# A transformer block on eight cores: interleaved score operands, products two steps at a time, and a reordered start and end

## What was changed

The rows of a score operand are interleaved: each group of four rows holds three parts of one dimension and one extra row, so 16 groups make 64 rows of a head and 128 rows of a pair. The DRAM copies put the part first; a store of one part is one DMA in place of two, a group's keys are loaded by three DMAs in place of four, and a group of query heads by six in place of four. The extra rows are written to DRAM once (`kept`) and each key buffer gets all 32 of them by one DMA. Loop products are issued two steps together after every odd step. For a maximum both main matmuls come ahead of the additions of the mask. Two chunks of the projection are issued inside the last steps but one group. VectorE makes high and low of the first weight column and of the third FFN chunk, and normalizes one tile of x; ScalarE normalizes one tile ahead of the FFN. TensorE multiplies zeros between the first transposes.

```diff
-PARTS = 3 * D
-ROWS = PARTS + 4
+ROWS = 4 * D
-ITEM_OUT = 16 * 2 * 2
+ITEM_OUT = 16 * 2
+WARM = (3, 3, 0, 2)
+BY_VECTOR = EARLY
...
-BESIDE_V = [[], [], [], [], [], M0[0:1], M0[1:2], M0[2:3], M0[3:4], M0[4:5], M0[5:6], M1[0:1], [("turn", 0)] + M1[1:2], M1[2:4], M1[4:5], M1[5:6]]
+BESIDE_V = [[], [], [], [], [], M0[0:1], M0[1:2], M0[2:3], M0[3:4], M0[4:5], M0[5:6] + M1[0:1], M1[1:2], [("turn", 0)] + M1[2:3], M1[3:4], M1[4:5], M1[5:6]]
...
-        k_parts = dram("k_parts", [H, 2, D, T])
-        q_parts = dram("q_parts", [H, 2, D, QW])
+        k_parts = dram("k_parts", [2, H, D, T])
+        q_parts = dram("q_parts", [2, H, D, QW])
+        kept = dram("kept", [2 * D, T])
...
             def store_parts(i):
...
-                    for half in range(2):
-                        sp.dma_start(to[g * HT:(g + 1) * HT, part, HALF * half:HALF * (half + 1), b * BLK:b * BLK + n],
-                                     src[:, i % 2, half, 0:n].bitcast(F32)).then_inc(parts_out[i], 16)
+                    sp.dma_start(to[part, g * HT:(g + 1) * HT].rearrange("h (w z) t -> (h w) z t", z=2)[:, :, b * BLK:b * BLK + n],
+                                 src[:, i % 2, :, 0:n].bitcast(F32)).then_inc(parts_out[i], 16)
...
             def load_k(n):
...
-                for s in range(2):
-                    load_parts(k_op[n % NBUF][s * ROWS:s * ROWS + PARTS], src[n, s], 0, k_in[n % NBUF])
+                for r, part in enumerate((0, 1, 0)):
+                    src = k_parts[part, SUB * n:SUB * (n + 1)].rearrange("(p s) d t -> (s d) p t", s=2)
+                    sp.dma_start(k_op[n % NBUF][r::4].bitcast(F32), src).then_inc(k_in[n % NBUF], 16)
...
             def extra_rows_k(buf, done):
-                for s in range(2):
-                    sp.dma_start(k_op[buf][s * ROWS + PARTS:(s + 1) * ROWS].bitcast(F32),
-                                 over(extra[:, 0:T].bitcast(F32), PAIRS, 1)).then_inc(done, 16)
+                sp.dma_start(k_op[buf][3::4].bitcast(F32), over(kept, PAIRS, 1)).then_inc(done, 16)
...
-            for i in range(1, 4):
+            for i in range(4):
                 store_parts(i)
-            for i, item in enumerate(ITEMS):
-                if item[1] == 0:
-                    sp.wait_ge(parts_out[i], ITEM_OUT)
+            for i in (0, 2):
+                sp.wait_ge(parts_out[i], ITEM_OUT)
+            load_k(0)
+            sp.wait_ge(parts_out[3], ITEM_OUT)
             load_q(0)
-            load_k(0)
+            store_parts(4)
             load_k(1)
-            for i in range(4, len(ITEMS)):
-                store_parts(i)
+            store_parts(5)
...
         (VectorE, ahead of xT_low_of)
+            for part, at in enumerate(halves):
+                dve.wait_ge(w_high_first, part + 1)
+                nc.vector.tensor_tensor(wqk_l[:, 0, at], wqk_raw[:, 0, at], wqk_h[:, 0, at].bitcast(F32), op=ALU.subtract).then_inc(w_low_first, 1)
...
         (VectorE, in the loop)
+                    if (n, u) == (NSUB - 1, 2):
+                        dve.wait_ge(f_in[BY_VECTOR], 16)
+                        nc.vector.tensor_copy(w_h[BY_VECTOR][:], w_raw[BY_VECTOR][:]).then_inc(f_high_dve, 1)
+                        weights_low(BY_VECTOR)
...
         (ScalarE, ahead of the FFN)
+            act.wait_ge(x2_shift, 1)
+            act.activation(yq[:, 0], x1[:, 0], ACT.Identity, bias=o_nm[:, 0:1], scale=o_rs[:, 0:1]).then_inc(x2_norm_first, 1)
...
         (TensorE, transposes)
+                    if b == 0:
+                        keep_warm(ps_qk[:, 1, 0], WARM[t])
...
         (TensorE, put, what == "max")
-                    for b in range(2):
+                    for b, s, t, half in blocks:
-                        if own:
-                            last = nc.tensor.matmul(to[:, OWN[t] % TT * P:(OWN[t] % TT + 1) * P], ident_b[:], above[:], start=False, stop=True)
+                    for b, s, t, half in blocks:
+                        if OWN[t] // TT == half:
+                            own = slice(OWN[t] % TT * P, (OWN[t] % TT + 1) * P)
+                            last = nc.tensor.matmul(ps_m[:, e % 2, b, own], ident_b[:], above[:], start=False, stop=True)
...
                 for pair in range(PAIRS):
+                    if n == NSUB - 2 and pair:
+                        project_beside(u)
                     scores(n, u, pair)
-                if small and w >= LAG:
-                    product(w - LAG)
                 for entry in maxima_of(n + 2)[u:u + 1]:
                     put(entry)
-                if not small and w >= LAG:
+                if w % 2 and w > LAG:
+                    product(w - LAG - 1)
                     product(w - LAG)
```

More of the change, by code:

```diff
@@ L366, in _ @@
                 load_x(t)
-            load_wqk(0)
+            for part in range(2):
+                at = slice(part * CC // 2, (part + 1) * CC // 2)
+                sp.dma_start(wqk_raw[:, 0, at], wqk[:, 0, at]).then_inc(w_first_in[part], 16)
+            load_wqk(1)
+            sp.dma_start(extra_raw[:], extras).then_inc(extras_in, 16)
             for t in range(TT, SLOTS):
                 load_x(t)
-            load_wqk(1)
             sp.dma_start(table[:], tables).then_inc(tables_in, 16)
@@ L379, in _ @@
             sp.wait_ge(extras_round, 1)
+            for s in range(2):
+                sp.dma_start(kept[D * s:D * (s + 1)], extra[:, 0:T].bitcast(F32)).then_inc(extras_kept, 16)
             sp.wait_ge(q_zero, 3)
             for s in range(2):
-                sp.dma_start(q_op[s * ROWS + PARTS:(s + 1) * ROWS, s].bitcast(F32),
-                             over(extra[:, T:T + QW].bitcast(F32), H // 2, 1)).then_inc(extras_out, 16)
-            store_parts(0)
+                sp.dma_start(q_op[s * ROWS + 11:(s + 1) * ROWS:4, s].bitcast(F32)[0:2],
+                             over(extra[2:4, T:T + QW].bitcast(F32), H // 2, 1)).then_inc(extras_out, 16)
+            sp.wait_ge(extras_kept, 32)
             sp.wait_ge(xT_ps, 2 * CC)
@@ L463, in _, with rotate @@
                 scale_and_shift(t)
-            w_low_of(0)
+            w_low_of(1)
+            for t in range(TT, SLOTS):
+                scale_and_shift(t)
+            pool.memset(extra[:].bitcast(F32), 0.0).then_inc(extra_zero, 1)
+            def rotate(i):
+                s, n = i % 2, half_rows(i)[2]
+                r = rotated(i)
+                pool.wait_ge(roped, 2 * i + 1)
+                pool.tensor_tensor(r[:, 0], rope_t[:, s, 0, 0:n], rope_t[:, s, 1, 0:n], op=ALU.subtract).then_inc(rot, 1)
+                pool.wait_ge(roped, 2 * i + 2)
+                pool.tensor_tensor(r[:, 1], rope_t[:, s, 2, 0:n], rope_t[:, s, 3, 0:n], op=ALU.add).then_inc(rot, 1)
+            w_low_of(2)
+            rotate(0)
+            rotate(1)
+            w_low_of(3)
+            for i in range(2, len(ITEMS)):
+                rotate(i)
             pool.memset(head_of[:], 1.0).then_inc(prep, 1)
@@ L521, in _ @@
                 inverse_deviation(o_var, o_ve, o_rs, o_rstd, t)
-            for t in range(TILES):
-                inverse_deviation(x2_var, o_ve, o_rs, x2_rstd, t)
-            pool.wait_ge(x2_low, TILES)
+            inverse_deviation(x2_var, o_ve, o_rs, x2_rstd, 0)
+            pool.wait_ge(x2_rstd, 1)
+            pool.tensor_scalar(o_nm[:, 0:1], o_mv[:, 0, 0:1], -1.0, o_rs[:, 0:1], ALU.mult, ALU.mult).then_inc(x2_shift, 1)
+            inverse_deviation(x2_var, o_ve, o_rs, x2_rstd, 1)
+            pool.wait_ge(x2_low, TILES + 1)
             for f in range(3, NF, 2):
@@ L558, in _ @@
             act.activation(q_op[:, :, ZERO[1]:ZERO[2]], zeros, ACT.Copy).then_inc(q_zero, 1)
-            for t in range(TT):
+            for t in range(TT - 1):
                 normalize(t)
@@ L580, in _ @@
             act.wait_ge(a_low, 1)
-            act.activation(a8_l[:], over(a_l[:], 8, 2), ACT.Copy).then_inc(a8_ready, 1)
+            act.activation(a8_l[:], over(a_l, 8, 2), ACT.Copy).then_inc(a8_ready, 1)
             for i in range(2, len(ITEMS)):
@@ L636, in _ @@
                         act.activation(prob[:, w % NPROB, pair], ps_s[:, (y - 1) % NS], ACT.Exp, scale=D ** -0.5).then_inc(s_exp, 1)
-                    if u == LAG - 1 and n:
-                        take_y(n - 1, ALL)
+                        if (u, pair) == (LAG, 0) and n:
+                            take_y(n - 1, ALL)
                 if n == 0:
@@ L705, in _ @@
                 norm_stats(t)
-            dve.wait_ge(wqk_in[0], 16)
-            nc.vector.tensor_copy(wqk_h[:, 0], wqk_raw[:, 0]).then_inc(w_high_first, 1)
+            last = TT - 1
+            dve.wait_ge(x_rstd, TT)
+            nc.vector.tensor_scalar(xs[:, last], xs[:, last], meanvar[:, last, 0:1], rstd[:, last:last + 1],
+                                    ALU.subtract, ALU.mult).then_inc(x_norm_last, 1)
+            halves = [slice(part * CC // 2, (part + 1) * CC // 2) for part in range(2)]
+            for part, at in enumerate(halves):
+                dve.wait_ge(w_first_in[part], 16)
```

(99 more changed lines are left out.)

153 lines of the change are left out of this document (72 added, 81 removed).

## The computation

```python
def attn(x):                     # 32 heads of 16
    q, k, v = split(x @ w_attn.T)
    q, k = rope(q), rope(k)
    y = softmax(causal(q @ k.T / sqrt(16))) @ v
    ak, av = (adapter @ w_attn.T)[k, v]        # 10 prefix rows
    y += gating * softmax(q @ ak.T / sqrt(512)) @ av
    return y @ w_proj.T
def ffn(x):                      # 512 -> 1376 -> 512
    return (silu(x @ W_gate.T) * (x @ W_up.T)) @ W_down.T
x = x + layernorm(attn(layernorm(x)))
return x + layernorm(ffn(layernorm(x)))
```

## The kernel as it stood

| | before |
|---|---|
| median of 3 runs | 250.56 us (249.52 to 251.05) |
| profiled execution, its own time | 249.18 us |
| its span on the slowest core (4) | 247.5 us; cores 242.1 to 247.5 |
| PE / DVE / ACT / POOL busy | 92% / 61% / 49% / 30% |
| mean granted TensorE clock, core 4 | 0.972 |
| q1 DMA: packets, MB, share of 16 engines | 13712, 30.65, 45.8% |

### Profiler output for the unedited kernel

How to read it: one execution, slowest core, us unless ns; L and a number is a source line. 1 busy time by engine, 2 the same in 40 slices (tenths; PEclk the granted TensorE clock), 3 DMA queues, 4 the chain that set the end, 5 groups by cost and what they waited for, 6 DMA issues and landing times.

```text
span 247.5 us, 4196 instructions; the slowest of 8 cores (242.1 to 247.5 us)
## 1 busy us (share of the span) xinstructions
PE 227.2 (92%) x1599; PEld 160.7 (65%) x1600; DVE 151.0 (61%) x245; ACT 120.3 (49%) x193; POOL 73.9 (30%) x84
## 2 busy tenths in 40 slices
PE   5896999987399999999999999999998899999991
PEld 1464888756277776555555555545674879999990
DVE  7584597754039767768687778735158276435435
ACT  5746661023101324696776565578654654611112
POOL 8599767430000000112720521112203735500002
PEclk9997999999859999999999999999999799999999
DMA  6998035776988936092933410034049900000002
GB/s 160 225 359 281 3 52 154 210 224 142 204 303 159 178 69 244 4 209 76 226 76 58 104 29 0 4 127 132 0 148 314 408 26 0 3 0 0 4 0 85
DMA packets 13732, 30.92 MB, mean 125 GB/s; under 512 B 2380, under 2 KB 5708, under 8 KB 13584
## 3 DMA queue, kind: packets, MB, share of 16 engines
q1 hardware_dynamic: 13712, 30.65, 45.8%
HBM read 24.42 MB, written 5.77 MB: 122 GB/s over the span
## 4 chain that ended last, share of the span: by engine, by line
PE 66%; DMA 11%; SPq 7%; POOL 4%; DVE 4%; ACT 3%; issue 2%; POOLq 0%; DVEq 0%; ACTq 0%
PE ps_gu L1156 12%; PE ps_m L1000 11%; PE ps_s L1031 10%; PE ps_y L1060 10%; PE ps_t L944 6%; PE ps_d L1165 6%; SPq L325 4%; DMA k_op<-k_parts 4%; DMA k_parts<-part_l 3%; DMA wqk_raw<-in_wqk 3%; PE ps_m L1113 2%; POOL wqk_l L458 2%; PE ps_m L1003 2%; PE ps_qk L934 1%; PE ps_m L1011 1%
## 5 line engine op out<-in xcount | busy, mean ns | idle before, releaser
L636 ACT ACTIVATE prob<-ps_s 128x512 f32<-128x512 f32 x96 | 52.0, 597 | 22.6 <-PE ps_s L1031 21.6
L771 DVE TENSOR_REDUCE neg<-ps_m 128x1 f32<-128x1024 f32 x32 | 38.7, 1220 | 17.9 <-PE ps_m L1003 17.7
L508 POOL TENSOR_SCALAR_AFFINE_SELECT prob<-prob 128x512 f32<-128x512 f32 x16 | 10.2, 640 | 105.6 <-ACT prob L636 105.6
L1000 PE MATMUL ps_m<-k_op,q_op 104*128 104x512 f32 x96 | 34.2, 431 | 3.9 <-DMA k_op<-k_parts 3.9
L1031 PE MATMUL ps_s<-q_op,k_op 104*128 104x256 f32 (+1 forms) x128 | 34.7, 372 | 0.0
L1060 PE MATMUL ps_y<-prob,v 128*17 128x128 f32 (+1 forms) x480 | 28.0, 327 | 0.4 <-ACT y_sb L621 0.2
L1000 PEld LDWEIGHTS ps_m<-k_op,q_op 104*128 104x128 f32 x96 | 17.6, 193 | 11.5 <-issue 4.7
L768 DVE TENSOR_REDUCE neg<-ps_m 128x2 f32<-128x1024 f32 x16 | 19.6, 1226 | 8.1 <-PE ps_m L1003 8.1
L1031 PEld LDWEIGHTS ps_s<-q_op,k_op 104*128 104x128 f32 x128 | 18.5, 191 | 5.2 <-ACT prob L636 3.0
L453 POOL TENSOR_TENSOR w_l<-w_raw,w_h 128x1536 fp32r<-128x1536 f32 x5 | 17.4, 3499 | 11.2 <-ACT w_h L554 8.4
L889 DVE TENSOR_TENSOR hf<-sl,ps_gu 128x256 f32<-128x256 f32 x11 | 4.6, 419 | 19.3 <-PE ps_gu L1156 19.3
(11 more groups left out here) (159 smaller groups left out, 433.0 us busy)
## 6 DMA issues: line engine op xcount, KB each, us to landing
w_raw<-in_w_ffn SPq DMA_DIRECT2D x11, 768.0 KB, 7.5
k_op<-k_parts SPq DMA_DIRECT2D x16, 256.0 KB, 4.9
xs<-in_x SPq DMA_DIRECT2D x8, 256.0 KB, 7.0
wqk_raw<-in_wqk SPq DMA_DIRECT2D x4, 512.0 KB, 10.3
k_parts<-part_h SPq DMA_DIRECT2D x8, 256.0 KB, 5.2
k_parts<-part_l SPq DMA_DIRECT2D x8, 256.0 KB, 3.9
k_op<-k_parts SPq DMA_DIRECT2D x16, 128.0 KB, 5.2
table<-in_tables SPq DMA_DIRECT2D x1, 1024.0 KB, 10.3
```

Source lines behind the costliest of these rows:

```text
L636: act.activation(prob[:, w % NPROB, pair], ps_s[:, (y - 1) % NS], ACT.Exp, scale=D ** -0.5).then_inc(s_exp, 1)
L771: nc.vector.tensor_reduce(neg[:, n % 2, which, pair, 1:2], ps_m[:, e % 2].rearrange("p b n -> p (b n)"), axis=AX.X, op=ALU.max, negate=Tru ...
L1000: last = nc.tensor.matmul(to, q_op[:, s, PAIRS * n + pair, t * P:(t + 1) * P], keys[:, pair, half * BLK:(half + 1) * BLK], start=True, sto ...
```

## Timing with the edit

Change in run time: -6.7%.

| | before | after |
|---|---|---|
| median | 250.22 us (249.52 to 251.05, 4 runs) | 232.65 us (232.45 to 235.38, 4 runs) |
| ratio, 95% interval | | 0.933 (0.924 to 0.942) |
| profiled execution: spans of the cores | 242.1 to 247.5 us | 228.2 to 231.0 us |

The change takes 17.6 us off; 238 us had been forecast, in a range of 230 to 249. In some executions pairs of cores run at a lower granted clock from start to end; all comparisons here leave those executions, or those cores, out.

What follows compares the result with a forecast made beforehand. The prediction took the kernel to be bound by TensorE in nearly all stages, busy for 92% of the span. Its terms 5 + 6 + 1 + 2.6 made about 14.5 us, taken as 12.5, for 238 us in a range of 230 to 249.

Steps and rivals of the forecast that it cites:

- The operands ahead of the loop: Ahead of the loop: most of TensorE's waits for first keys (3.9 us) and low weights (2.2 us) go, counted 5 us.
- four causes named: Ahead of the loop: half as many DMAs, extra rows rounded earlier, keys before queries, first low weights by VectorE; together 5 us.
- The 256 KB of extra rows for each key buffer: Ahead of the loop: the extra rows' 256 KB for each key buffer takes a little of the gain back.
- The pairs of products: In the loop: a pair pays the idle weight loads once; 17 of 24 merges times 0.35 us, 6 us.
- The mask additions: In the loop: grouping the two causal additions of one maximum in three gives perhaps 1 us.
- Behind the loop: Behind the loop: 1.6 us of projection move into steps with slack; normalization before the FFN loses perhaps 1 us; 2.6 together.
- an FFN that stays: The FFN: 40 us at full TensorE use, expected to stay.
- The discount of 2 us for new waits: On the whole sum: some gain will meet new waits, so about 14.5 us is taken as 12.5.
- the feared case: In the loop: pairs hold scores back, 0.4 us for each of 24, operands no earlier: 256 us; slower has chance 0.07.

## Looking back

### Why the forecast had the direction and the order of size, and where its sum failed

The kernel became 17.6 us faster, 250.2 to 232.65 us, where 12.5 had been forecast. The main causes are operands that are ready earlier ahead of the attention loop, where the median core gains 8.2 us, and products issued in pairs, which shorten the loop by 4.9 us. The causes that runs isolate are the pairs with 4.8 us, the extra rows written early with about 4 us, and the 128-row layout with 2.4 us; the trace shows 1.8 us more in the FFN. That makes 13.0 us. The other 4.6 us were not run apart: the first low weights by VectorE in place of GpSimd, the shorter adapter products, and cores that no longer fall to the lower clock are in them, and the parts may not add up exactly.

**The operands ahead of the loop, forecast 5 us.** The mechanism was right, the term too small. The two of TensorE's waits that the forecast named on the slowest core (3.9 us for the first keys, 2.2 us for low weights) are gone, and the first maximum comes 6.9 us earlier on the median core, 66.5 to 59.6 us. The forecast counted these two waits alone. A third one, for the adapter's keys that ScalarE copies, was 1.5 to 2.4 us on the cores of the kernel before and is 0.7 us at most now; on the slowest core of before it is

```profile
PE ps_a L960 <- ACT ad_k L587: 2.1, 1, 2.1
```

Of the 6.9 us, 2.4 come before the first values are computed: the products for queries and keys end 1.3 us earlier on the median core, and the adapter's products behind them take 1.0 us less. Of the four causes named, the early extra rows carry most: moved forward in the old kernel and nothing else, they took it to 247.28 us, ratio 0.984 (0.979 to 0.990), though the keys were still waited for there, 1.5 to 5.2 us. The layout was worth 2.4 us, as with 104 rows again the changed kernel took 235.07 us. Fetching the keys ahead of the queries, the third, was worth about 1 us at most: with the queries first the kernel took 232.61 us, and its median core ended 1.1 us later. The fourth, the low weights by VectorE, was not run apart. The 256 KB of extra rows for each key buffer, before 64 KB, were counted as a cost; they hold the issuing queue for less time, 1.9 us for two DMAs of 32 rows where four DMAs of four rows at the same early place needed 7.2 us. How much of the layout's 2.4 us that is was not run apart.

**The clock, not counted.** Behind its long wait TensorE of the kernel before runs at 0.50 of its clock for 3 us and at 0.59 for 3 more on the slowest core; some cores are hit and some not, and the kernel's time is that of the slowest. The three cores that need 27.7 to 28.5 us from the first maximum to the first score, where the others need 25.2 to 25.9, are the three slowest. So the slowest core gained 16.5 us where the median core gained 15.0. Zeros multiplied in that wait, with no operand any earlier, made the old kernel 1.3 us faster (0.2 to 2.3). The clock falls a second time at the start of the FFN, as told below.

**The pairs of products, forecast 6 us.** Nearly right, at 4.8 us: with single products, and ScalarE's copy of the sums in its old place, the changed kernel took 237.49 us and its loop 81.5 us in place of 76.6. A group of four heads went from 11.2 to 10.2 us. The cost that is paid once is seen in the weight loads, which stand idle for 0.42 us behind a product. What makes it is not shown. The Trainium skill's page TensorEngine Tiling (Array Packing), under Key Properties, says that a change of tiling mode drains the engine. That would fit products of 17 columns, whose outputs stand 32 rows apart, between scores on the full array, and the idle stretches of 0.36 to 0.42 us beside a product. But the products are also float32 where the scores are float32r, and 0.27 us of idle weight loads stand ahead of the mask's additions too, which are bfloat16 on the full array; the runs do not tell these apart.

**The mask additions, forecast 1 us.** About 0.6 us, hidden in the loop's sum. The loop with single products and all the other edits takes 81.5 us, before 81.0, but it holds two chunks of the projection that it did not hold before. The five head groups ahead of these are 0.6 us shorter in sum than before; that this is the mask additions' work, and not another edit's of the maxima, was not run apart.

**Behind the loop, forecast 2.6 us, with an FFN that stays.** The size came out at 2.2 us, the place did not. From the last score to the first FFN matmul the kernel gained 0.4 us. With single products the stretch was 14.8 us, 0.9 less than before, so that the projection's move did gain behind the loop; but the two chunks made the loop about 1.0 us longer, and with pairs 0.5 us more is left to do behind it. The FFN, which the forecast took for 40 us of full TensorE use, was 49.2 us long, and it came down to 47.4 us. On four of the eight cores of before TensorE waits 2.1 to 2.2 us in it for the third chunk's low half, which VectorE makes while GpSimd makes another's. On core 0 of the kernel before, the wait (us in total, times, longest) and the two engines (start us, us):

```profile
PE ps_gu L1156 <- DVE w_l L809: 2.2, 1, 2.2
```

```profile
188.24 7.16 POOL L453 TENSOR_TENSOR w_l<-w_raw,w_h 128x1536 fp32r<-128x1536 f32 x2 [2.78 <-DVE x2T_l L883]
...
191.96 5.05 DVE L809 TENSOR_TENSOR w_l<-w_raw,w_h 128x1536 fp32r<-128x1536 f32 x1
```

In the changed kernel VectorE makes it in the loop's last group, in 1.75 us:

```profile
153.99 1.75 DVE L843 TENSOR_TENSOR w_l<-w_raw,w_h 128x1536 fp32r<-128x1536 f32 x1
```

The other four cores, the slowest among them, do not wait for that half, and lose the same time another way: TensorE's granted clock is 0.57 to 0.59 in the first 4 us of their FFN, at 1.00 behind that, and the half is ready by the time they need it. These 4 us on core 4, and on core 0, which waits (us, busy us of PE, PEld, DVE, ACT and POOL, granted clock, DMA share, GB/s):

```profile
192.60:196.60 4.00, 3.96 (x21) 3.99 (x21) 0.66 (x2) 2.94 (x3) 3.26 (x1) 0.57 1.01 418
```

```profile
187.50:191.50 4.00, 3.96 (x33) 4.00 (x34) 1.08 (x3) 3.30 (x5) 3.26 (x1) 1.00 0.93 306
```

On two of the waiting cores the clock falls behind the wait as well, and their FFN takes 50.5 us. After the change no core waits for that half, and all eight run the FFN at 1.00. The profile page of the kernel before shows the slowest core alone; another core's waits, and the granted clock of this one's first FFN matmuls, would have shown that the FFN does not stay. Why the clock falls on four cores and not on the others stays open. The Trainium skill's page SBUF — State Buffer, under SBUF: two separate sides, says that VectorE with two operands from SBUF and GpSimd take a shared pair of ports one after the other, each for a whole instruction. This trace agrees: 5.05 us is about the 1.75 us of the operation alone and 3.5 us of one of GpSimd's.

**The discount of 2 us for new waits** was not needed. TensorE waits 1.0 us in the whole loop for ScalarE's exponentials, where the feared case had 0.4 us for each of 24 pairs. (Those are 9.6 us, which from 250.6 us lead to 260 and not to the 256 us that it gave, unless gains elsewhere were taken off without a word.) Such a wait does lurk beside the pairs: with single products and the copy of the sums left in its new place, the kernel took 243.66 us, 6.3 us of them waits for that copy.

### What to carry to other kernels

Before costing a store or load by its bytes, look how long it holds the queue that issues it and what stands behind it there: here four small DMAs cost more than two that were four times as large in all. Where small matmuls on part of the array stand between full ones, try them in batches, as here each such group came with about 0.4 us of idle weight loads; undo such a batch together with the copies that were placed for it, or the experiment measures both. Where work was moved into a stage, compare the pieces of the stage that did not receive it, since the whole hides what they gained. Where the time is that of the slowest core, read the waits of several cores, since a wait that drops the clock on some of them sets the time of all.

### What the runs showed of the hardware

- A DMA's time in the issuing queue does not go by its bytes: 7.22 us for four that write 4 rows from a tile on the chip (32 KB each), 1.89 us for two that write 32 rows from DRAM (256 KB each). The first four took 3.6 to 3.9 us when issued some 11 us later, between stores. How much of it is the rows, the source or the moment was not run apart.
- Behind its wait for the first keys TensorE ran at 0.50 of its clock on core 4 of the kernel before; with zeros multiplied in such a wait it ran at 1.00 behind it.
- In the 10 us ahead of the FFN all cores of the kernel before ran at 0.99 or 1.00; in its first 4 us four of them ran at 0.57 to 0.59 and four at 1.00.
- The same subtraction of 128 x 1536 took VectorE 1.75 us alone and 5.05 us beside GpSimd's.
- Zeros between the first transposes changed little: spans of 228.4 to 231.5 us without them, 228.2 to 231.0 with them, and a granted clock of 1.00 from 10 to 30 us either way.
